# Loading x by quadrants, swapping row halves of the scanned input, and moving two weight quadrants back in the load queue

**Trace summary.** How to read it: one execution, slowest core, us unless ns; L and a number is a source line. 1 busy time by engine, 2 the same in 40 slices (tenths; PEclk the granted TensorE clock), 3 DMA queues, 4 the chain that set the end, 5 groups by cost and what they waited for, 6 DMA issues and landing times.

```text
span 2054.5 us, 27742 instructions; the slowest of 8 cores (2043.0 to 2054.5 us)
## 1 busy us (share of the span) xinstructions
PE 1977.8 (96%) x9952; PEld 909.0 (44%) x9952; DVE 1523.7 (74%) x1127; ACT 1219.7 (59%) x1468; POOL 90.8 (4%) x135
## 2 busy tenths in 40 slices
PE   5788989999999999999999999999999999989997
PEld 2344444444444444444444444444444444434443
DVE  3455845788858894889588966988588948788862
ACT  5535556455775577556765576558655775435483
POOL 0000010000000000000000000000000000000000
PEclk9898999999999999999999999999999999999999
DMA  9998963676488557865687558864885578526566
GB/s 303 280 292 278 315 216 139 206 230 246 152 200 237 212 204 164 227 236 201 160 220 235 223 161 202 246 246 148 194 236 215 211 161 225 210 76 177 200 171 156
DMA packets 64997, 432.00 MB, mean 210 GB/s; under 512 B 8672, under 2 KB 8896, under 8 KB 15584
## 3 DMA queue, kind: packets, MB, share of 16 engines
q1 hardware_dynamic: 46224, 330.47, 47.3%
q0 software_dynamic: 17296, 97.64, 20.9%
q10 hardware_dynamic: 1344, 2.11, 0.4%
HBM read 340.94 MB, written 89.26 MB: 209 GB/s over the span
## 4 chain that ended last, share of the span: by engine, by line
PE 90%; DMA 6%; ACT 1%; DVE 1%; issue 1%; SPq 0%; DVEq 0%; ACTq 0%; POOLq 0%
PE z L529 17%; PE z L531 17%; PE z L534 17%; PE w L529 13%; PE w L531 13%; PE w L534 13%; DMA XR<-wmod 3%; DMA mr_d<-NT 1%; DMA XC<-xt 1%; PE w L551 1%; DMA SV<-a1t 1%; DMA TT<-wmod 1%; PE w L592 0%; PE z L551 0%; DVE YB L772 0%
## 5 line engine op out<-in xcount | busy, mean ns | idle before, releaser
L529 PE MATMUL z<-OR,WR 128*128 128x512 bf16 x1664 | 637.4, 383 | 27.2 <-DVE OR L662 17.8
L531 PE MATMUL z<-OR,WR 128*128 128x512 bf16 x1664 | 637.2, 383 | 0.0
L529 PE MATMUL w<-OR,WR 128*128 128x512 bf16 x1280 | 487.9, 381 | 0.0
L531 PE MATMUL w<-OR,WR 128*128 128x512 bf16 x1280 | 487.7, 381 | 0.0
L534 PE MATMUL z<-OR,WR 128*128 128x512 bf16 x1664 | 429.2, 381 | 0.0
L534 PE MATMUL w<-OR,WR 128*128 128x512 bf16 x1280 | 329.0, 379 | 0.0
L529 PEld LDWEIGHTS z<-OR,WR 128*128 128x128 bf16 x1664 | 163.9, 99 | 230.1 <-issue 39.9
L534 PEld LDWEIGHTS z<-OR,WR 128*128 128x128 bf16 x1664 | 163.6, 98 | 199.3 <-issue 5.3
L531 PEld LDWEIGHTS z<-OR,WR 128*128 128x128 bf16 x1664 | 164.0, 99 | 195.8 <-issue 5.7
L696 DVE TENSOR_TENSOR OR<-YB,OR 128x2048 bf16<-128x2048 f32 x48 | 110.0, 2291 | 128.5 <-ACT OR L1149 128.5
L529 PEld LDWEIGHTS w<-OR,WR 128*128 128x128 bf16 x1280 | 125.7, 98 | 154.9 <-issue 8.3
(11 more groups left out here) (168 smaller groups left out, 2036.7 us busy)
## 6 DMA issues: line engine op xcount, KB each, us to landing
WR<-ws_d SPq DMA_DIRECT2D x168, 1024.0 KB, 6.7
XA<-x SPq DMA_DIRECT2D x32, 1024.0 KB, 13.6
SQ<-xt SPq DMA_DIRECT2D x28, 1024.0 KB, 7.2
out<-XC SPq DMA_DIRECT2D x28, 1024.0 KB, 10.8
out<-XC POOLq DMA_DIRECT2D x28, 1024.0 KB, 14.3
XC<-x POOLq DMA_DIRECT2D x21, 1024.0 KB, 11.7
XR<-wmod POOLq DMA_DIRECT2D x32, 512.0 KB, 10.2
SS<-mr_d POOLq DMA_DIRECT2D x14, 1024.0 KB, 5.1
```

Of the source, the lines that this page charges most:

```text
L529: te.matmul(ps[:], WR[:, wslot, 0, kk, c], OR[:, oslot, 0, kk, :], start=(first and kk == 0), stop=False, skip_group_check=True)
L531: te.matmul(ps[:], WR[:, wslot, 0, kk, c], OR[:, oslot, 1, kk, :], start=False, stop=False, skip_group_check=True)
```

**Old kernel.**

| what | value |
|---|---|
| median of 3 runs | 2052.31 us (2050.38 to 2057.05) |
| profiled execution | 2056.39 us, span of its slowest core 2054.5 us |
| spans of the 8 cores | 2043.0 to 2054.5 us |
| TensorE / VectorE / ScalarE busy | 96% / 74% / 59% of the span |
| 0 to 45 us, 45 to 105 us: share of the DMA engines in use | 0.94, 0.95 |
| 125 to 190 us: TensorE busy, share of the DMA engines in use | 52.65 of 65 us, 0.87 |
| 1800 to 1870 us: TensorE busy | 60.89 of 70 us |

**Reference program.**

```python
mod = (silu(c) @ wmod).reshape(16, 6, 1, -1)      # sa, ca, ga, sb, cb, gb; ga, gb kept away from 0
h = layernorm(x) * (1 + ca) + sa                  # x: (16, 4096, 1024) float32
h = h @ w_in.T + b_in
y[t] = sigmoid(a) * y[t-1] + b * h[t]             # scan over time
x = x + ga * (y @ w_out.T + b_out)
h = layernorm(x) * (1 + cb) + sb
x = x + gb * tanh(h @ weight @ aux1 @ aux2 + bias)
```

**Patch.** It (1) issues the loads of aux2's quadrants 1 and 3 behind the token tiles and w_in, and ScalarE converts them (`o_hi`) later; (2) loads each quadrant of x as soon as its place in XA is free; (3) puts `spread_load(0)`, which waits for the moments' trip through DRAM, behind more of ScalarE's start-up work, and `g_evict(0, 3)` ahead of `hi(0, 1)`; (4) uses the other row half first in type 2 (SWAP, with w_out rolled by half to match), so that in the last chunk only products 5 and 6 need the last quadrant's scan; NG-4 leaves LATE, its scans of three quadrants run during its own products and the fourth within the next stage; (5) interleaves the last four evictions with the last four output updates.

```diff
-LATE = (0, NG - 4)
+LATE = (0,)
+SWAP = (2, 3, 0, 1)
...
         def t_src(n, o):
             X = src_of(n)
-            return [X[:, 0], X[:, 0], SV[:, 2], X[:, 1], X[:, 3], X[:, 0], X[:, 2]][o]
+            a, b, c, d = SWAP if SEQ[n][0] == 2 else range(4)
+            return [X[:, a], X[:, a], SV[:, 2], X[:, b], X[:, d], X[:, a], X[:, c]][o]
...
+            def x_first(q):
+                sy.dma_start(out=XA[:, q], in_=x_h[0, q]).then_inc(s_xq[q], 16)
...
             raw_load(2)
-            sy.dma_start(out=YB[:, 1], in_=a2_h[1]).then_inc(s_yq[1], 16)
-            sy.dma_start(out=YB[:, 3], in_=a2_h[3]).then_inc(s_yq[3], 16)
             raw_load(3)
             for b in range(2):
                 for h in range(2):
                     xt_load(0, b, h)
             for q in (0, 3, 2, 1):
                 sy.dma_start(out=XA[:, q], in_=win_h[q]).then_inc(s_xq[q], 16)
-            for e in range(6):
+            sy.dma_start(out=YB[:, 1], in_=a2_h[1]).then_inc(s_yq[1], 16)
+            sy.dma_start(out=YB[:, 3], in_=a2_h[3]).then_inc(s_yq[3], 16)
+            for e in range(4):
                 prep_out(0, e)
+            sy.wait_ge(s_pc, 3)
+            x_first(1)
+            prep_out(0, 4)
+            prep_out(0, 5)
+            x_first(0)
+            sy.wait_ge(s_pc, 4)
+            x_first(3)
             sy.wait_ge(s_plo, 7)
-            for q in (0, 1, 3, 2):
-                sy.dma_start(out=XA[:, q], in_=x_h[0, q]).then_inc(s_xq[q], 16)
+            x_first(2)
             prep_out(0, 6)
...
# VectorE, traw (X[:, 0..3] become X[:, a..d] as above)
-                    ve.wait_ge(s_scan, 4 * k + 4)
+                    ve.wait_ge(s_scan, 4 * k + (3 if k == NCH - 1 and i < 3 else 4))
...
# VectorE, start-up
-            for i in range(1, 4):
-                apply(0, i)
+            apply(0, 1)
+            apply(0, 2)
+            lo(0, 0)
             traw(0, 0)
-            lo(0, 0)
+            apply(0, 3)
             traw(0, 1)
...
# VectorE, stages
+                if n == NG - 3:
+                    scan(n - 1, 3)
...
+                if n == NG - 4:
+                    scan(n, 0)
                 evict(n, EV12)
                 if nx:
-                    if le_ap is None:
+                    if n == NG - 4:
+                        scan(n, 1)
+                        scan(n, 2)
+                        lo(n + 1, 0)
+                        traw(n + 1, 0)
+                    elif le_ap is None:
...
-                elif late:
-                    scan(n, 1)
-                    scan(n, 2)
-                    evict_scan(n)
-                    lo(n + 1, 0)
-                    traw(n + 1, 0)
-                    traw(n + 1, 1)
-                    lo(n + 1, 1)
-            evict(NG - 1, EV11)
-            fin_last()
+            evict(NG - 1, EV11, 0, 1)
+            for m in range(1, 4):
+                evict(NG - 1, EV11, m, m + 1)
+                fin_last(m - 1)
+            fin_last(3)
...
# ScalarE, start-up
-            o_hi(2)
             tokens(0, 0, 0)
             g_evict(0, 0)
...
             md_evict(2)
             md_evict(3)
+            o_hi(2)
             o_hi(3)
             prep_hi(0, 0)
             md_evict(4)
...
             g_evict(0, 1)
-            spread_load(0)
             prep_hi(0, 4)
...
             md_evict(10)
+            spread_load(0)
             md_evict(11)
...
+            g_evict(0, 3)
             hi(0, 1)
             affine(0, 3)
-            g_evict(0, 3)
...
# ScalarE, stages: in NG-4, hi(n + 1, 0) behind c21(n)
-                if nx:
+                if nx and n != NG - 4:
                     hi(n + 1, 0)
...
                 c21(n)
+                if n == NG - 4:
+                    hi(n + 1, 0)
...
-        woutt=quads(f32(inputs["L0_attn_w_out"]).T),
+        woutt=quads(np.roll(f32(inputs["L0_attn_w_out"]).T, D // 2, axis=0)),
```

More of the change, by code:

```diff
@@ L701, in traw @@
                 t, k = SEQ[n]
+                a, b, c, d = SWAP if t == 2 else range(4)
                 if t == 2:
-                    ve.wait_ge(s_scan, 4 * k + 4)
+                    ve.wait_ge(s_scan, 4 * k + (3 if k == NCH - 1 and i < 3 else 4))
                 else:
@@ L710, in traw @@
                         ve.wait_ge(s_wlo, 10)
-                    ve.tensor_tensor(SV[:, 2], X[:, 1], X[:, 0], ALU.subtract).then_inc(s_t, 1)
+                    ve.tensor_tensor(SV[:, 2], X[:, b], X[:, a], ALU.subtract).then_inc(s_t, 1)
                 elif i == 1:
@@ L714, in traw, with evict @@
                     ve.wait_ge(s_t, 4 * n + 1)
-                    ve.tensor_tensor(X[:, 0], X[:, 3], SV[:, 2], ALU.subtract).then_inc(s_t, 1)
+                    ve.tensor_tensor(X[:, a], X[:, d], SV[:, 2], ALU.subtract).then_inc(s_t, 1)
                 elif i == 2:
-                    ve.tensor_tensor(X[:, 1], X[:, 3], X[:, 1], ALU.subtract).then_inc(s_t, 1)
+                    ve.tensor_tensor(X[:, b], X[:, d], X[:, b], ALU.subtract).then_inc(s_t, 1)
                 else:
-                    ve.tensor_tensor(X[:, 0], X[:, 0], X[:, 2], ALU.subtract).then_inc(s_t, 1)
-            def evict(n, e):
+                    ve.tensor_tensor(X[:, a], X[:, a], X[:, c], ALU.subtract).then_inc(s_t, 1)
+            def evict(n, e, m0=0, m1=4):
                 t, k = SEQ[n]
@@ L729, in evict @@
                     ve.wait_ge(s_oac[q], 16 * k)
-                for m in range(4):
+                for m in range(m0, m1):
                     ve.wait_ge(s_mm, mm_cnt(n, o, m))
@@ L739, in evict @@
                                                 sv[:, m], ALU.mult, ALU.add).then_inc(s_ev, 1)
[L741 to L757, removed]
             def scan(n, i):
@@ L785, in add, with fin_last @@
                                  ALU.add).then_inc(s_add, 1)
-            def fin_last():
+            def fin_last(m):
                 ve.wait_ge(s_xr, 16 * (NCH + 1))
                 pl = G3_PLACE[3]
[L791 to L794, removed]
+                ve.wait_ge(s_tanh, 3 * NCH - 1 + m + 1)
+                ve.scalar_tensor_tensor(XA[:, pl, m], XA[:, pl, m], MOD[:, 40 + m, 0:1],
+                                        XR[:, m], ALU.mult, ALU.add).then_inc(s_fin, 1)
             def sums(l, i):
@@ L1019, in vector_program @@
                     traw(n + 1, 1)
-                if t == 1 and n:
+                if t == 1 and n and n < NG - 4:
                     scan(n, 0)
@@ L1143, in hi @@
                     if t == 2:
-                        sc.wait_ge(s_scan, 4 * k + 4)
+                        sc.wait_ge(s_scan, 4 * k + (3 if k == NCH - 1 and o < 6 else 4))
                     else:
@@ L1510, in scalar_program @@
                     g_evict(1, 3)
-                elif late:
-                    hi(n + 1, 0)
-                    hi(n + 1, 1)
             scale(NG - 1, 2)
```

**Outcome.** Run time stayed within half a per cent, down by 0.42%.

| | before | after |
|---|---|---|
| median, us (4 runs each) | 2053.22 (2050.38 to 2057.05) | 2045.36 (2042.62 to 2046.17) |
| profiled execution, us | 2056.39 | 2045.24 |
| span of a core, mean of the 8, us | 2047.5 | 2038.0 |
| last modulation tile's products begin, mean of the 8 cores, us | 320.6 | 320.6 |
| wait at the end of NG-4, every core, us | 9.10 or 9.11 | 0.53 to 0.56 |

The ratio of after to before is 0.9958, with a 95% interval of 0.9939 to 0.9977: the kernel is faster, by about half of what was forecast. In some executions a die or a pair of cores showed a lower granted clock and ended later (a pair by some 20 us, in seven of the twelve executions with two loads put back), so the ratios leave out executions with a slow die, and the kernel with two loads put back is read by the cores and executions without such a pair.

The account below looks back on a forecast made before the run. TensorE was taken to be busy for 96% of the span, so only its idle time could be won: 9 (boundary) + 6 (start-up) + 1 (end) = 16 us, so 2036 us, with a range from 2027 to 2046.

Parts of the forecast that it names:

- 9 us at the last chunk's boundary: End of stage NG-4: nearly all of TensorE's 9.1 us wait goes, 8 to 9 us, a little more from the clock.
- 6 us in the start-up: Start-up: of 12.2 us of TensorE's waits for ScalarE, 6 us counted as won, waits for modulation tiles taking part back.
- 1 us at the end: End of kernel: of four updates, 2.73 us in all, behind the last eviction, two remain: about 1.2 us won.
- three waits of TensorE for ScalarE: Start-up: waits of 4.7, 3.8 and 3.7 us, shortened by the later moments' wait, earlier token tiles and a moved-up eviction.
- "a few us" later: Start-up: aux2's quadrants land late, so the conversion at 59.35 us starts a few us later, a modulation eviction behind it.
- modulation tiles would take part of the gain back: Start-up: DMA engines nearly full, so waits for modulation tiles take back part of the 12.2 us; 6 us counted.

**Why the time fell by half of what was forecast.**

The prediction was right in direction and its range, 2027 to 2046 us, held the time, close to its slow end: forecast 2036 us, measured 2045.36 us against 2053.22 us before (ratio 0.9958, 0.9939 to 0.9977). Of its three terms, 9 us at the last chunk's boundary, 6 us in the start-up and 1 us at the end, only the first came.

**The main cause of the gain is the last chunk's boundary.** With that part of the change alone (row halves swapped, the scans of stage NG-4 taken into this stage and the next) the kernel took 2045.97 us, and its eight cores ended at 2037.9 us on average, as with the whole change (2038.0; 2047.5 before). With the row halves swapped, the next stage's first five products need three quadrants' scans and not four, and all three end while TensorE still works; its wait fell from 9.1 to 0.5 us. The 7 to 14 matmuls right behind it, which had run at half clock after the gap and started 0.43 us apart instead of 0.22, run at full clock; from the boundary to the last product it takes 2.2 us less on average. The forecast, 8 to 9 us and a little more for the clock, was right in mechanism and 2 us low.

**The start-up was forecast to give 6 us and gave nothing.** The products of the last modulation tile (the last of 48 weight tiles of 512 KB in the start-up) begin at 320.6 us on average over the cores, before and after. The prediction took three waits of TensorE for ScalarE, 12.2 us together, and counted 6 us of them as won; that is the step that failed. The waits themselves went as forecast, but it also moved the loads of two of aux2's quadrants back in SyncE's queue, and put their conversion "a few us" later with a modulation eviction behind it. That was the right mechanism with a term far too small. Issued behind the token tiles and w_in, the two loads took 41.8 and 46.0 us from issue to landing (core 7), where the same two had taken 20.4 and 23.5 (core 2). The second conversion moved from 59.35 to 73.45 us on these cores, 14 us later, and the first from 36.3 to 68.6 us. ScalarE, which runs its program in order, evicted no modulation row between 55.80 and 77.12 us, and TensorE waited 9.7 us for one in a single piece (5.9 to 11.3 us on the eight cores). On average over the cores the waits for product evictions fell from 8.0 to 4.3 us, but those for modulation rows rose from 6.9 to 11.8 and those for modulation tiles from 17.5 to 18.9, so nothing was left.

This was tested by putting loads back. With the loads of aux2 and of x and the first conversion as before, and the rest of the change kept, the kernel took 2036.69 us (ratio 0.9919, 0.9905 to 0.9932), and the last modulation tile came 6.7 us earlier. That this is nearly the forecast time is in part luck: the boundary gave 2 us more than forecast and the end 2 us less. With aux2's loads and the first conversion alone put back, cores 0 to 5 ended 5.6 us earlier than with the change (2031.9 against 2037.5 us; cores 6 and 7, at a lower granted clock in that execution, are left out). So the late quadrants are the cost, and x's earlier loads bring nothing that shows: the first step on x stands in VectorE's order behind a weight that waits for ScalarE (28.64 us idle before it), so x was not what it waited for. The late loads did win one thing: TensorE's wait near 46 us, gone with the change because the token tiles land sooner (the first at 31.4 us instead of 40.0 on core 2), is back with both loads put back (1.7 to 3.5 us on seven of the cores). With the four modulation evictions set ahead of the late conversions, the 9.7 us went, but 5.4 us of waiting for the late operand and 8.1 us for another eviction came (core 2), and the time rose to 2049.82 us.

**That modulation tiles would take part of the gain back was right.** With the loads of aux2 and x put back, TensorE's waits in the start-up fell from 17.3 us (before) to 10.6 us outside the tiles, and those for the tiles grew from 17.5 to 20.8 us: 3.3 of 6.7 us came back as new waits for transfers. That the last modulation tile still came 6.7 us earlier goes with the clock, whose mean grant over 45 to 315 us rose from 0.940 to 0.956 (0.945 with the change; means of the cores), which fits fewer products running slowly behind a long wait; how much each gave was not separated. The DMA engines are nearly full: 334 to 341 GB/s from 20 to 60 us on the cores before and with the loads put back, 304 to 327 with the change. The Trainium skill (HBM Reference, Specifications (TRN2)) puts a core's share at about 358 GB/s when both cores of a pair stream; the rows of 334 to 341 GB/s lie just below it and agree.

**The interleaved last updates were forecast to give 1.2 us and gave none.** From TensorE's last product to the end it took 11.7 us before, 12.0 us with the boundary alone and 12.7 us with the change (means of the cores). The end is not the last update: SyncE's last waits are for transfers, before (core 2) and then after (core 7):

```profile
SPq L462 <- DMA out<-XA: 2.7, 1, 2.7
SPq L463 <- DMA out<-XA: 2.2, 1, 2.2
```

```profile
SPq L476 <- DMA out<-XA: 4.1, 1, 4.1
...
SPq L477 <- DMA out<-XA: 1.5, 1, 1.5
```

The upper line of each is the wait for the accumulating transfers of 1 MB, the last of which GpSimd issued some 4 us before the end of the last product; the lower is the stores of the last updates. The updates do end 1.1 us earlier, 2.4 us behind the last product instead of 3.5. But the last store, issued that much earlier, lands 10.9 us behind the last product instead of 10.5, and the wait for the accumulating transfers grows from 3.4 to 5.9 us (means of the cores). That the stores, now overlapping them for longer, slow those transfers down is likely but was only argued. The Trainium skill (DMA: Bandwidth & Descriptors, Issuing engines are not separate DMA queues) says that transfers started by different engines share the same 16 DMA engines; the two waits that trade time agree with it.

The sum as measured on the average core: -10.8 at the boundary, 0.0 in the start-up, +1.0 at the end, -9.8 us; the cores' mean fell by 9.5 us. The metric, the slowest core, fell by 7.9 us, less than the mean: the cores of one execution differ in the start-up (315.7 to 329.5 us for the last modulation tile before, 317.0 to 327.9 after), and which core is last changes (cores 7, 5, 1 and 5 in the four executions with the change).

**What to carry to other kernels.**

Before a load is put further back in a full queue, work out when it lands (the bytes now ahead of it, on its own queue and on others, over the rate the trace shows), whether it had filled a wait of that queue, and what stands behind its first use on the engine that runs in order: here two loads that nobody had waited for became one wait of 9.7 us, because unrelated evictions stood behind their conversion. A dependence at the end of a chain can be met by changing which operand is needed last; swapping the two row halves and taking the scans into the stages was worth 10.8 us. Read the end of a kernel from the waits of the queue that closes it: here work moved off the last engine gained nothing, because the last transfer landed no sooner.

**What was not expected.**

- The wait of 9.1 us was dearer than its length: behind it the stretch to the last product took 2.2 us longer on average, with the granted clock at 0.95 over 70 us around it instead of 1.00 (at half clock, 1.2 GHz, for 6.8 us on core 2, and at full clock, 2.4 GHz, for the rest).
- Two transfers that nobody had waited for took twice as long once they stood last in the queue (41.8 and 46.0 us from issue to landing, against 20.4 and 23.5), with each no larger than before (1 MB). Issued 21 us later as well, they landed some 43 us later.
